# Transfers of weights, taps and row parts issued by ScalarE, and a new order of stages on four engines

### What is the reference?

```python
xn = layernorm(x)
qkv = silu(causal_dwconv(xn @ qkv_w.T, conv_w))          # 4 taps
q, k, v = split(qkv);  q = l2norm(q) * DK ** -0.5;  k = l2norm(k)
alpha = exp(log_sigmoid(xn @ gk_w.T) / 16);  beta = sigmoid(xn @ b_w.T)
def step(S, (q_t, k_t, v_t, a_t, b_t)):                  # over 512 tokens
    S = S * a_t
    delta = (v_t - k_t @ S) * b_t
    S = S + outer(k_t, delta)
    return S, q_t @ S
o = o * rsqrt(mean(o * o) + 1e-5) * out_norm_w * silu(xn @ g_w.T)
s = o @ o_w.T
f = (sigmoid(xn @ tern(w1).T) * (xn @ tern(w2).T)) @ tern(w3).T
out = x + s * silu(f)
```

### Which lines change?

ScalarE's queue issues the next item's k and v weights (behind `P1`), this item's gate weights (behind `P5`), the next item's taps (behind the tanh of `H5`), the next item's row parts (behind `QR3`) and the next item's q weights (behind the tanh of `G3`). SyncE keeps the first item's, the output weights and the round trip of the blocks. The row parts go in two transfers rather than six, with another order of the twelve rows in `HX`, and the constant that picks a head by row follows it. The lists of PE, ACT and DVE stand in a new order; that of POOL is unchanged.

```diff
@@ -75,17 +75,17 @@
 
 ORDER = dict(
     pe="""
-        Ra3 P0 P1 Rb3 P2 Rc3 SK E0 E1 E2 TV GR E3 Lc0 TK GT Ld0 P3 Le0 OT0 P4 Lf0 Lc1 OT1 Rb0 Ld1
-        OUT0 Le1 Rc0 Rd0 OT2 P5 OUT1 Ra1 OT3 OUT2 G0 Rb1 Lf1 Rc1 QK0 Rd1 SQ0 SQ1 G1 Ra2 OUT3 SQ2 Rb2
-        SQ3 Rc2 QK1 QK2 Rd2 QR1 G2 QR2 G3 QK3 QR3""".split(),
+        Ra3 P0 P1 Rb3 P2 Rc3 SK E0 E1 TV GR Lc0 E2 E3 GT TK Ld0 P3 Le0 OT0 P4 Lf0 Lc1 OT1 Rb0 OUT0
+        Ld1 Rd0 P5 Rc0 OT2 OUT1 Ra1 OT3 OUT2 Rb1 G0 Le1 G1 SQ0 Rc1 QK0 SQ1 SQ2 Rd1 SQ3 Lf1 QR1 Ra2
+        QK1 OUT3 Rb2 QK2 QK3 Rd2 QR2 Rc2 G2 QR3 G3""".split(),
     act="""
-        P0 P1 Rb3 H0 SK P2 H1 Rc3 E0 Ro3 E1 E2 TV GS Lc0 E3 TK FS0 P3 Le0 FS1 Lf0 H2 Lc1 Rb0 H3 FS2
-        P4 Le1 Rc0 FS3 H4 P5 H5 Rb1 Lf1 G0 SQ0 SQ1 Rc1 SQ2 Ro0 G1 SQ3 Rb2 QR1 G2 Ro1 Rc2 QR2 Ro2 G3
-        QR3""".split(),
+        P0 P1 H0 Rb3 SK P2 H1 Rc3 E0 E1 Ro3 TV GS E2 Lc0 E3 TK FS0 P3 Le0 FS1 H2 Lf0 P4 Lc1 Rb0 FS2
+        H3 FS3 P5 Rc0 Ro0 H4 H5 Rb1 SQ0 G0 SQ1 G1 SQ2 Le1 SQ3 Rc1 Lf1 Ro1 QR1 Rb2 Rc2 QR2 G2 Ro2 QR3
+        G3""".split(),
     dve="""
-        Ra3 Ca0 Cb0 Cc0 Ca1 H0 Cb1 Cc1 Ca2 SK H1 Lt Rs3 FN Cb2 Cc2 Ld0 GT BB0 BB1 OT0 BB2 BB3 Ca3
-        Cb3 Cc3 Ld1 H2 OT1 Ca4 OUT0 Cb4 Rd0 Cc4 OT2 H3 OUT1 Ra1 Ca5 Cb5 Cc5 OT3 H4 H5 G0 OUT2 QK0
-        Rd1 Ra2 G1 OUT3 SQ3 Rs0 QK1 QK2 Rd2 G2 Rs1 QK3 Rs2 G3""".split(),
+        Ra3 Ca0 Cb0 Cc0 Ca1 H0 Cb1 Cc1 Ca2 SK H1 Lt Rs3 FN Cb2 GT Ld0 BB0 BB1 BB2 BB3 Cc2 OT0 Ca3 H2
+        Cb3 Cc3 OT1 OUT0 Ca4 Ld1 Cb4 H3 Cc4 Rd0 Ca5 OT2 OUT1 Cb5 Ra1 H4 Cc5 OT3 OUT2 H5 G0 G1 Rs0
+        QK0 Rd1 SQ3 Ra2 OUT3 QK1 QK2 Rs1 QK3 Rd2 G2 Rs2 G3""".split(),
     pool="""
         Rk0 Rk1 SK FN Rk2 IV0 IV1 IV2 QR1 QR2 QR3""".split())
 BACK = ("FN", "FS", "OT", "OUT")
@@ -370,8 +370,28 @@
             ks=3, rr=3, y=4, ye=4, o=4, oe=4, su=3, s=3, kh=3, o2=4, sr=4, fx=1, nf=1, fs=4, otp=4, ot=4,
             outp=4, acc=4).items()}
         C["outp"].start = 1
-        for name, per in dict(wkv=1, wq=1, wg=1, cl=1, wol=1, rowl=6, dgw=4, dgr=1, eye=1, tuw=1, ur=8).items():
+        for name, per in dict(wkv=1, wq=1, wg=1, cl=1, wol=1, rowl=2, dgw=4, dgr=1, eye=1, tuw=1, ur=8).items():
             C[name] = Count(sem(name + "_dma"), per, 16)
+
+        def weights(eng, n, name, lo, hi):
+            wait(eng, C["proj"], n - 1, 2 if lo == 0 else NT)
+            eng.dma_start(wt[:, lo:hi], wa[n % NG, :, lo:hi]).then_inc(C[name].sem, 16)
+
+        def gate_weights(eng, n):
+            wait(eng, C["proj"], n, 6)
+            eng.dma_start(wt[:, 2:6], wa[n % NG, :, 6:NT]).then_inc(C["wg"].sem, 16)
+
+        def taps(eng, n):
+            wait(eng, C["conv"], n - 1, 18)
+            eng.dma_start(cwt[:], cw[n % NG]).then_inc(C["cl"].sem, 16)
+
+        def row_parts(eng, n):
+            wait(eng, C["ep"], n - 1, 4)
+            wait(eng, C["qrp"], n - 1, 3)
+            eng.dma_start(GX[0:3].rearrange("p c (h t) -> p (c h) t", h=HG),
+                          rows[16 * n:16 * n + 16].rearrange("r a t -> a r t")).then_inc(C["rowl"].sem, 16)
+            eng.dma_start(HX[3:15], rows[256 + 16 * n:272 + 16 * n].rearrange("(c h) a t -> (h a) c t", h=HG)
+                          ).then_inc(C["rowl"].sem, 16)
 
         def bank(name):
             return banks[RING_AT[name] % BANKS]
@@ -467,7 +487,7 @@
                     mm.then_inc(C["sqp"].sem, 1)
 
                 def exponent(n, p, c):
-                    wait(pe, C["rowl"], n, 6)
+                    wait(pe, C["rowl"], n, 2)
                     wait_bank(pe, f"E{c}", n)
                     b = bank(f"E{c}")
                     pe.matmul(b[:, :], idb[:, :], cau[:, :].unsqueeze(1).to_broadcast([P, HG, P]), start=True, stop=False)
@@ -631,6 +651,10 @@
                     act.copy(xr[t % 2][:, :], bank(f"P{t}")[:, :])
                     act.activation(cacc[t % 2][:, :], bank(f"P{t}")[:, :], ACT.Identity,
                                    scale=cwt[:, t, 3:4]).then_inc(C["raw"].sem, 1)
+                    if t == 1 and n < NI - 1:
+                        weights(act, n + 1, "wkv", 0, 2)
+                    if t == 5:
+                        gate_weights(act, n)
 
                 def silu_tanh(n, p, t):
                     wait(act, C["conv"], n, 3 * t + 3)
@@ -638,6 +662,8 @@
                     if t < 2:
                         wait(act, C["gate"], n - 1, HG)
                     act.activation(th[t % 2][:, :], cacc[t % 2][:, :], ACT.Tanh, scale=0.5).then_inc(C["th"].sem, 1)
+                    if t == 5 and n < NI - 1:
+                        taps(act, n + 1)
 
                 def gate_tanh(n, p, h):
                     wait(act, C["proj"], n, 7 + h)
@@ -646,6 +672,8 @@
                     else:
                         wait(act, C["gate"], n, h - 1)
                     act.activation(th[h % 2][:, :], bank(f"G{h}")[:, :], ACT.Tanh, scale=0.5).then_inc(C["th"].sem, 1)
+                    if h == 3 and n < NI - 1:
+                        weights(act, n + 1, "wq", 2, 6)
 
                 def gram_scaled(n, p, _):
                     wait(act, C["kn_"], n, 1)
@@ -676,6 +704,8 @@
                     wait(act, C["bp"], n, 4)
                     wait(act, C["qt"], n, c - 1)
                     act.activation(gr[:, :], bank(f"QR{c}")[:, :], ACT.Exp).then_inc(C["eq"].sem, 1)
+                    if c == 3 and n < NI - 1:
+                        row_parts(act, n + 1)
 
                 def lc(n, p, c):
                     wait(act, C["x32"], n, c + 1)
@@ -1054,33 +1084,9 @@
 
             @block.sync
             def _(sp):
-                def weights(n, name, lo, hi):
-                    wait(sp, C["proj"], n - 1, 2 if lo == 0 else NT)
-                    sp.dma_start(wt[:, lo:hi], wa[bass.ds(n % NG, 1), :, lo:hi].rearrange("a p t k o -> (a p) t k o")
-                                 ).then_inc(C[name].sem, 16)
-
-                def gate_weights(n):
-                    wait(sp, C["proj"], n, 6)
-                    sp.dma_start(wt[:, 2:6], wa[bass.ds(n % NG, 1), :, 6:NT].rearrange("a p t k o -> (a p) t k o")
-                                 ).then_inc(C["wg"].sem, 16)
-
-                def taps(n):
-                    wait(sp, C["conv"], n - 1, 18)
-                    sp.dma_start(cwt[:], cw[bass.ds(n % NG, 1)].rearrange("a p t i -> (a p) t i")).then_inc(C["cl"].sem, 16)
-
-                def row_parts(n):
-                    wait(sp, C["ep"], n - 1, 4)
-                    wait(sp, C["qrp"], n - 1, 3)
-                    i = n % NI
-                    for a in range(3):
-                        g = rows[bass.ds(i * 16, 16), a, :].rearrange("(o r) t -> o r t", o=1)
-                        sp.dma_start(GX[a:a + 1].rearrange("p c (h t) -> p (c h) t", h=HG), g).then_inc(C["rowl"].sem, 16)
-                        h = rows[bass.ds(256 + i * 16, 16), a, :].rearrange("(c h) t -> h c t", h=HG)
-                        sp.dma_start(HX[3 + 4 * a:7 + 4 * a], h).then_inc(C["rowl"].sem, 16)
-
                 def out_weights(n):
                     wait(sp, C["outp"], n - 1, 4)
-                    sp.dma_start(wot[:], wo[bass.ds(n % NG, 1)].rearrange("a p h d -> (a p) h d")).then_inc(C["wol"].sem, 16)
+                    sp.dma_start(wot[:], wo[n % NG]).then_inc(C["wol"].sem, 16)
 
                 def blocks_out(n, p):
                     wait(sp, C["bp"], n, 4)
@@ -1109,38 +1115,21 @@
                             src = tri_d.rearrange("(b u q) r t -> b q r u t", b=4, q=2)[b, q]
                             sp.dma_start(dst, src).then_inc(C["ur"].sem, 16)
 
-                def body(k, p):
-                    n, q = k + 1, (p + 1) % 2
-                    weights(n + 1, "wkv", 0, 2)
-                    first = isinstance(k, int) and k == -1
-                    if first:
-                        gate_weights(n)
-                    blocks_out(n, q)
-                    if not first:
-                        gate_weights(n)
-                    taps(n + 1)
-                    row_parts(n + 1)
-                    weights(n + 1, "wq", 2, 6)
-                    store_inverses(n)
-                    place_inverses(n, q)
-
-                weights(0, "wkv", 0, 2)
-                taps(0)
-                weights(0, "wq", 2, 6)
+                weights(sp, 0, "wkv", 0, 2)
+                taps(sp, 0)
+                weights(sp, 0, "wq", 2, 6)
                 out_weights(0)
                 for q in range(4):
                     sp.wait_ge(s_split, 5)
                     sp.dma_start(rows[q * P:(q + 1) * P], rowp[:, q]).then_inc(s_rows, 16)
                 sp.wait_ge(s_rows, 64)
-                row_parts(0)
-                body(-1, 1)
-                body(0, 0)
-                for n in range(1, NI - 1):
-                    body(n, n % 2)
-                    out_weights(n)
-
-                for name, m in (("wkv", 1), ("wq", 1), ("cl", 1), ("rowl", 6)):
-                    wait(sp, C[name], NI, m)
+                row_parts(sp, 0)
+                for n in range(NI):
+                    blocks_out(n, n % 2)
```

(6 more changed lines are left out.)

### What did one profiled run look like?

How to read it: one execution, slowest core, us unless ns; L and a number is a source line. 1 busy time by engine, 2 the same in 40 slices (tenths; PEclk the granted TensorE clock), 3 DMA queues, 4 the chain that set the end, 5 groups by cost and what they waited for, 6 DMA issues and landing times. The chain is left out here.

```text
span 1338.8 us, 21533 instructions
## 1 busy us (share of the span) xinstructions
PE 1192.9 (89%) x7202; PEld 846.8 (63%) x7202; DVE 821.2 (61%) x1622; ACT 615.9 (46%) x1269; POOL 640.6 (48%) x1233
## 2 busy tenths in 40 slices
PE   4676889998999999999999998989898999588898
PEld 3443657675767676667676666767675758375565
DVE  5444657675758575757575757576767675354433
ACT  1333455464646464646463637363636464232111
POOL 4044555555464646373728282828373746350500
PEclk9678999999999999999999999999999999798999
DMA  3011111211212120303030303030312121300111
GB/s 123 21 48 40 49 41 49 56 50 45 60 32 73 30 75 27 79 25 80 18 82 9 85 18 88 17 88 17 74 32 61 44 58 47 113 17 0 36 39 51
DMA packets 99444, 66.82 MB, mean 50 GB/s; under 512 B 76620, under 2 KB 84108, under 8 KB 99340
## 3 DMA queue, kind: packets, MB, share of 16 engines
q1 hardware_dynamic: 99340, 65.50, 18.3%
HBM read 54.60 MB, written 10.88 MB: 49 GB/s over the span
## 5 line engine op out<-in xcount | busy, mean ns | idle before, releaser
L423 PE MATMUL bank<-xnT,wt 128*128 128x512 f32 x640 | 322.2, 633 | 39.8 <-DMA wt<-in_wa 39.8
L768 DVE SCALAR_TENSOR_TENSOR taps<-taps,cwt 128x511 f32<-128x511 f32 (+2 forms) x288 | 231.7, 808 | 62.1 <-ACT taps L632 57.3
L1023 POOL TENSOR_TENSOR blkU<-blkU,blkt 128x126 f32<-128x126 f32 (+22 forms) x496 | 205.6, 415 | 38.9
L1020 POOL TENSOR_TENSOR blkt<-blkU,blkB 128x126 f32<-128x126 f32 (+22 forms) x496 | 192.8, 389 | 60.5 <-DMA blkB<-diag 22.9
L423 PEld LDWEIGHTS bank<-xnT,wt 128*128 128x128 f32 x640 | 120.5, 199 | 152.5 <-issue 102.9
L1049 POOL TENSOR_TENSOR Kh<-Kn,wk 128x512 f32<-128x512 f32 x48 | 49.7, 1050 | 223.6 <-PE bank L584 223.6
L499 PE MATMUL bank<-wot,OT 128*128 128x256 f32 x512 | 122.4, 382 | 0.0
L499 PEld LDWEIGHTS bank<-wot,OT 128*128 128x128 f32 x512 | 94.7, 190 | 25.1 <-issue 13.9
L640 ACT ACTIVATE th<-taps 128x512 f32<-128x512 f32 x96 | 60.5, 631 | 94.0 <-DVE taps L768 94.0
L1029 POOL TENSOR_TENSOR rk<-kx,nhalf 128x4 f32<-128x4 f32 x16 | 22.6, 1412 | 163.0 <-DVE kx L796 163.0
L727 ACT ACTIVATE OB<-OB,fo 128x128 f32<-128x128 f32 x256 | 81.5, 391 | 32.9 <-POOL fo L1042 32.5
(11 more groups left out here) (190 smaller groups left out, 2346.9 us busy)
## 6 DMA issues: line engine op xcount, KB each, us to landing
wt<-in_wa SPq DMA_DIRECT2D x33, 512.0 KB, 3.9
wot<-in_wo SPq DMA_DIRECT2D x16, 512.0 KB, 3.9
blkB<-diag SPq DMA_DIRECT2D x16, 512.0 KB, 3.9
wt<-in_wa SPq DMA_DIRECT2D x17, 256.0 KB, 3.8
diag<-BP SPq DMA_DIRECT2D x64, 64.0 KB, 2.1
blkU<-in_cst SPq DMA_DIRECT2D x16, 256.0 KB, 2.8
tri_d<-blkU SPq DMA_DIRECT2D x16, 256.0 KB, 4.3
U<-tri_d SPq DMA_DIRECT2D x128, 32.0 KB, 2.1
```

The costliest lines, as they stand in the source:

```text
L423: mm = pe.matmul(bank(name)[:, :], wt[:, t if t < 6 else t - 4, kk, :], xnT[:, kk, bass.ds((n // NG) * SEQ, SEQ)], start=(kk == 0), stop=( ...
L768: dve.scalar_tensor_tensor(a[:, d:SEQ], b[:, 0:SEQ - d], cwt[:, t, 3 - d:4 - d], a[:, d:SEQ], ALU.mult, ALU.add).then_inc(C["conv"].sem, 1)
L1020: pool.tensor_tensor(t, col, row, ALU.mult).then_inc(sub.sem, 1)
L1023: pool.tensor_tensor(u, u, t, ALU.subtract).then_inc(sub.sem, 1)
```

### What were the times without the change?

| | |
|---|---|
| time, median of 3 | 1340.64 us (1339.52 to 1340.93) |
| the profiled execution | 1340.57 us, span 1338.8 us |
| mean granted TensorE clock | 0.956 |
| PE busy | 1192.9 us (89%) |
| DVE busy | 821.2 us (61%) |
| POOL busy | 640.6 us (48%) |
| ACT busy | 615.9 us (46%) |
| PEld busy | 846.8 us (63%) |

### What was expected?

TensorE's order was taken to bound the kernel, busy 1192.9 of 1338.8 us, so only its idle time could be gained. Terms of -33, -11 and +7 us summed to -37 us, about 1304 us, range 1284 to 1328 us.

### Faster or slower?

The edit saved 5.4% of the run time.

| | before | after |
|---|---|---|
| time, median of four runs | 1340.43 us | 1267.95 us (1266.61 to 1269.53) |
| ratio to before | | 0.946, 95% interval 0.9444 to 0.9477 |
| span of the profiled execution | 1338.8 us | 1267.3 us |
| PE busy / idle in the span | 1192.9 / 145.9 us | 1175.6 / 91.7 us |
| mean granted clock | 0.956 | 0.968 |

The kernel is 72.5 us faster, where about 37 us were forecast. The span is 71.5 us shorter: PE's idle time fell by 54.2 us and its busy time by 17.3 us. `SK`, the sums of squares of k, comes once per item and marks the items here. By stretch, cut at PE's first `SK` matmul of item 0, item 1 and item 15: to item 0 both take 55 us; from there to item 1, 68 us become 63; the fourteen items behind take 54 us less (966 to 912); the tail takes 12.5 us less (249.8 to 237.3); 9.9 us of these are the wait of the last item's `Lc`, which is gone.

A forecast was written before the change was run, and what follows sets the result against it.

The forecast's parts named there:

- the sum: Whole kernel: -33 us, -11 us and +7 us, all of them waits of TensorE, give -37 us, about 1304 us.
- The wait for q weights: Before `P2`: weights issued behind `G3`'s tanh land inside 5.3 us of matmuls; about 2.2 us from each of 15 items, -33 us.
- The waits of `QR3` and `Lc`: `QR3` waits 16.9 us for exponentials, `Lc` 17.8 us for inverted blocks; earlier `BB` and matmuls between `QR` stages give -11 us.
- a third of the two: Share of `QR3`'s 16.9 us and `Lc`'s 17.8 us of waiting that the new order was counted to save: -11 us.
- New waits: Across the items: ScalarE spends some 2.5 us per item on issuing and banks turn in a new order, +7 us.
- The way to the other side: At `G0`: gate weights issued 6.5 us late make it wait 3.2 us in 16 items, about 1355 us; slower 0.08.

### Why was the prediction wrong?

The direction was right and the size was half: 37 us forecast, 72.5 us measured, 1267.95 us and so below the range of 1284 to 1328 us. Of what was missing, 17.3 us are busy time of TensorE, which the sum put at nothing, and 17 us are idle time beyond the 37 us of the sum.

The main cause of the gain is the position of transfers in SyncE's program. Before, SyncE waited for `QR3`, TensorE's last matmul of the q decay in an item, issued six row parts (3.3 us), then the next q weights, and only then the store of the inverted blocks, which GpSimd had finished 6.2 us earlier. Two chains hung on it, the one to the next q projection and the one to the block products `Lc`, and TensorE waited at the end of each. With only these few lines of SyncE's program reordered, on one queue, with six row parts and the old order of stages, the kernel took 1287.8 us: 53 of the 72.5 us. With the transfers on ScalarE's queue, row parts merged into two, and the old order of stages it took 1279.6 us, and the new order brings the rest. The new order without the queues took 1313.8 us. The two parts, 61.5 and 27.4 us alone, overlap, since either one takes away most of the wait for q weights.

**The wait for q weights (-33 us forecast): right.** The forecast said that the transfer would land inside the 5.3 us of work behind `G3`, and it does: it is issued as `G3`'s tanh starts (760.07 us), landed 4.5 us later, and the q projection `P2` began at 764.82 us. `P2`'s own waits fell from 33.4 to 0.9 us; with the gate's, the row fell from 39.8 to 4.4 us, -35.4 us.

**The waits of `QR3` and `Lc` (-11 us forecast, "a third of the two"): the step that failed.** `QR3` waited for ScalarE's exponentials, and `Lc`, the first product with the inverted blocks, waited for these blocks. The forecast priced `Lc`'s wait as a matter of where the stage `BB`, which prepares the blocks, stands in the list. The runs show that it was the same queue: with SyncE's program reordered and the lists untouched it fell from 17.8 to 5.3 us. The store stood one place behind the q weights in the very stretch that the forecast read; whoever reads on by two rows of SyncE's timeline sees it go out at 597.81 us, land at 601.96 and hold `Lc` until 610.28. `Lc`'s wait went to zero, -17.8 us. `QR3`'s did not shrink as forecast: it moved ahead of `G3` and grew from 16.9 to 21.5 us. (It was 0.7 us per item in the loop, as the forecast read it, but 7.0 of the 16.9 us lay in item 0, and the growth is there too: 11.5 us.) Together that is -13.2 us, close to the forecast's -11 by luck: one part of it is larger than the whole term and the other has the opposite sign. With the new order alone `Lc` waited 28.0 us, more than before.

**A wait's row was taken for the worth of its chain: this failed too.** The forecast took the 2.2 us in front of the q projection as all that its lateness cost. A wait for the scaled output fell from 5.3 to 0.8 us; it was gone as well with SyncE's program reordered, so it hung on the same chains. Another, for the decay's exponential (5.3 us in all before), went with the new order: it stayed with only the queues changed. Together PE's idle time fell by 54.2 us, where the sum had 37.

**Busy time was put at nothing, and it was 17.3 us.** The sum held only waits. TensorE's busy time fell by 17.3 us with the same 7202 matmul instructions: 10.7 us in the fourteen items of the loop and 6.8 us in the first. The granted clock rose from 0.98 to 0.99 and from 0.69 to 0.78 there. Eight slow q projections behind the wait for weights (2.70 to 3.66 us each, where the others took 1.98) are 10.2 us of it. Why the first item's clock rose is not shown. The faster clock is not a gain of its own in the old kernel: with 1.7 us of spare matmuls put into the wait, the q projection ran fast in every item and the kernel took 1343.8 us, since the blocks' chain took the time back. With both chains short, in the reordered SyncE program, busy time is 1175.9 us, like the changed kernel's 1175.6, though 40 of its 7202 matmuls have no record in that trace.

**New waits (+7 us forecast): about the size, but not for the reasons given.** The forecast set them against ScalarE's time for issuing and the new turn of the banks. In the loop ScalarE's copy of `RY` now holds the state stage `Rc3` for 0.5 us in most items, 6.7 us in all against 2.0. It comes with the new order and not with the issuing: with the new order alone it was 5.6 us, with the queues alone 2.0. In ScalarE's new list the tanh of `H0` stands ahead of that copy.

**The way to the other side: not taken in the loop.** The forecast feared that the gate weights, now issued behind ScalarE's passes over `P5`, would come too late for `G0`. In one item of the loop ScalarE came to `P5` at 726.84 us, issued at 726.90, and `G0` began at 732.88 without a wait: 6.0 us, with about 4 needed. The issue did not even stand behind both passes, as the forecast had it: it went out while the first one ran. The fear was sound all the same: with the queues changed and the old order of stages, `G0` of the first two items waited 9.5 and 3.9 us. In the first, ScalarE came to `P5` 6 us behind its matmuls. In the changed kernel only the first item's `G0` waits, 3.6 us (3.7 before).

### What carries over to other kernels?

A queue's program is a serial engine of its own: for every transfer, set the time at which its data was ready beside the time at which it was issued, and read on to everything that stands behind the first wait, not only to the transfer that is late in the list of waits. Put transfers in the order in which they become ready before reaching for a second queue; here that alone gave 53 of 72.5 us. And where two chains start at one point and meet at another, as here from `QR3` to `Lc`, price both: a faster q projection alone gave nothing, since the blocks' chain then ended last.

### What did the runs show of the hardware?

A store of 256 KB landed in 4.3 us (median of the loop) when it was issued 0.46 us behind a 512 KB load on the same queue, and in 2.0 us when issued with nothing large just ahead. It made 2 us per item, which I had not counted on. With the q weights moved ahead of the six row parts, and so 5 us ahead of the store, I had expected 1330 to 1338 us; the kernel took 1299.8 us. Fifteen times 2 us is an estimate of 30 us, most of that gap. A load issued 0.4 us behind the store did not slow it: in the reordered program the store landed in 2.1 us (median).

ScalarE's queue issues a transfer while an activation ahead of it in the program still runs: the activation started at 759.23 us and took 0.60 us, and the two row parts went out at 759.31 and 759.62. The k and v weights stand behind both passes over `P1`, and went out before the second had started:

```profile
764.13 0.59 ACT L651 COPY taps<-bank 128x512 f32<-128x512 f32 x1 [0.50 <-PE bank L443]
764.14 0.36 ACTq L378 DMA_DIRECT2D wt<-in_wa  x1
764.61 0.69 ACT L652 ACTIVATE taps<-bank,cwt 128x512 f32<-128x512 f32 x1
```

The second pass starts 0.48 us behind the first here, and also over `P0`, where nothing is issued between them (762.46 and 762.94). The six issues took 2.0 us per item in ScalarE's queue, and the profile does not count them as busy time.

A second issuing engine (with two row-part transfers for six) gave the loop nothing that order in one queue did not: 65.8 us per item either way. The Trainium skill, "DMA: Bandwidth & Descriptors", section "Issuing engines are not separate DMA queues", states that transfers from several engines run on the same 16 DMA engines, and that issuing from more of them "will only save the time on the sequencer". For the loop these two runs agree. The section also calls that time "usually small relative to the DMA itself". For one transfer that is so here, 0.36 to 0.54 us against a landing of 2.0 to 4.3 us; for seven in a row ahead of the store it was not. Of the 8.3 us by which the blocks started back later before the change, 2.5 were the wait for `QR3`, 3.7 the seven issues, and 2.1 the slower landing of the store.

TensorE's clock has two levels, 1.2 and 2.4 GHz. Behind the wait for q weights, an idle stretch of 1.8 to 2.5 us, the next four matmuls ran slow in eight of fifteen items (2.70 to 3.66 us against 1.98). The eight stood behind 2.2 to 2.5 us, the other seven behind 1.8 to 2.4. With that stretch filled but for 0.4 to 1.1 us, none of the fifteen ran slow, though the same transfers ran beside them; the granted clock from 123 to 1030 us was 1.00 where it had been 0.98.
